# Graph attention with residual and layer norm: the finishing steps of a window moved between slots

### What does this kernel compute?

```python
sent = einsum('ed,dhk->ehk', nodes[senders], Wi) + bi
recv = einsum('ed,dhk->ehk', nodes[receivers], Wj) + bj
x = mish(sent + recv)                       # x * tanh(softplus(x))
logits = einsum('ehk,k->eh', x, a_w) + a_b
maxs = segment_max(logits, receivers)
unnorm = exp(logits - maxs[receivers])
weights = unnorm / segment_sum(unnorm, receivers)[receivers]
out = segment_sum(sent * weights[:, :, None], receivers)
return layernorm(nodes + out)               # over 256, eps 1e-5
```

### What does the change do?

No instruction is added or removed. On VectorE the Newton steps (refine_a to refine_d) move from slot 0 to slot 1, the scaled result from the end of slot 0 to slot 2 between Mish product and clamp, the residual from the end of slot 1 to slot 2 ahead of the selection tiles, the layer-norm statistics and their aggregate from slot 2 to slot 3, and the division by the sum of weights from before the message product to behind it. On ScalarE the logarithm and exponential of the variance move from slot 3 to slot 0 of the next iteration, each one place later.

```diff
--- before.py
+++ after.py
@@ -770,24 +770,24 @@
                                        turned_ps[:, 0:TILES * HEADS].rearrange("p (j h) -> p j h", h=HEADS),
                                        ACT.Exp).then_inc(p_done, 1)
 
-                    b = i.shift(-3)
-                    if g == 3 and b.exists:
-                        act.wait_ge(mv_done, b.count(1, 1))
-                        act.activation(lnv[:, :], mv[:, 1:2], ACT.Ln, bias=eps_sb[:, 0:1]).then_inc(lnv_done, 1)
-
                     if i.exists:
                         act.wait_ge(cut_done, i.count(GROUPS, g + 1))
                         act.activation(e_buf[:, par, :, 0:cols], e_buf[:, par, :, 0:cols], ACT.Square,
                                        bias=1.0).then_inc(sq_done, 1)
 
-                    if g == 3 and b.exists:
-                        act.wait_ge(lnv_done, b.count(1, 1))
-                        act.activation(rs0[:, :], lnv[:, :], ACT.Exp, scale=-0.5).then_inc(rs0_done, 1)
+                    b = i.shift(-4)
+                    if g == 0 and b.exists:
+                        act.wait_ge(mv_done, b.count(1, 1))
+                        act.activation(lnv[:, :], mv[:, 1:2], ACT.Ln, bias=eps_sb[:, 0:1]).then_inc(lnv_done, 1)
 
                     if i.exists:
                         act.wait_ge(sq_done, i.count(GROUPS, g + 1))
                         act.activation(e_buf[:, par, :, 0:cols], e_buf[:, par, :, 0:cols], ACT.Ln,
                                        bias=1.0).then_inc(ln_done, 1)
+                    if g == 0 and b.exists:
+                        act.wait_ge(lnv_done, b.count(1, 1))
+                        act.activation(rs0[:, :], lnv[:, :], ACT.Exp, scale=-0.5).then_inc(rs0_done, 1)
+
                 def body(i):
                     for g in range(GROUPS):
                         slot(i, g)
@@ -1121,9 +1121,13 @@
                     if j.exists:
                         mish(j, h, 1 - par)
 
-                    if g == 0 and fourth.exists:
+                    if g == 1 and fourth.exists:
                         refine_a(fourth.count(1))
-                    if g == 0 and fourth.exists:
+                    if g == 2 and fourth.exists:
+                        dve.wait_ge(y_free, fourth.count(1, 1))
+                        scale_rows(fourth.buf, fourth.count(1))
+
+                    if g == 1 and fourth.exists:
                         refine_b(fourth.count(1))
 
                     if i.exists:
@@ -1134,12 +1138,18 @@
                     if g == 1 and third.exists:
                         dve.wait_ge(out_done, third.count(GROUPS, GROUPS))
                         dve.tensor_scalar(den[:, :], acc_ps[:, D:ROW], 1e-30, None, ALU.max).then_inc(den_done, 1)
-                    if g == 0 and fourth.exists:
+                    if g == 1 and fourth.exists:
                         refine_c(fourth.count(1))
                     if g == 1 and third.exists:
                         dve.wait_ge(den_done, third.count(1, 1))
                         dve.reciprocal(rden[:, :], den[:, :]).then_inc(rden_done, 1)
                     if g == 2 and third.exists:
+                        dve.wait_ge(acc_read, third.count(1, 1))
+                        dve.wait_ge(x_in[third.buf], third.uses(16))
+                        if fourth.exists:
+                            dve.wait_ge(y_done, fourth.count(1, 1))
+                        dve.tensor_tensor(yx[:, :], y[:, :], x_buf[:, third.buf, :], ALU.add).then_inc(yx_done, 1)
+                    if g == 3 and third.exists:
                         dve.wait_ge(yx_done, third.count(1, 1))
                         dve.bn_stats(stats[:, :], yx[:, :]).then_inc(stats_done, 1)
 
@@ -1159,14 +1169,6 @@
                         dve.tensor_tensor_scan(fwd2[:, :], pen_ps[:, 0:P], logit[:, :], carry_ps[:, 0:1],
                                                ALU.add, ALU.max).then_inc(fwd2_done, 1)
 
-                    if g == 1 and third.exists:
-                        dve.wait_ge(rden_done, third.count(1, 1))
-                        dve.tensor_tensor(y[:, :].rearrange("p (h c) -> p h c", h=HEADS),
-                                          acc_ps[:, 0:D].rearrange("p (h c) -> p h c", h=HEADS),
-                                          rden[:, :, None].broadcast_to([P, HEADS, HD]), ALU.mult).then_inc(acc_read, 1)
-                    if g == 0 and fourth.exists:
-                        refine_d(fourth.count(1))
-
                     j, h = behind(i, g, 8)
                     if j.exists:
                         dve.wait_ge(p_done, j.count(1, 1))
@@ -1175,16 +1177,14 @@
                         dve.tensor_tensor(sent, sent, weights[:, :, :, None].broadcast_to([P, width(h), HEADS, HD]),
                                           ALU.mult).then_inc(msg_done, 1)
 
-                    if g == 0 and fourth.exists:
-                        dve.wait_ge(y_free, fourth.count(1, 1))
-                        scale_rows(fourth.buf, fourth.count(1))
                     if g == 1 and third.exists:
-                        dve.wait_ge(acc_read, third.count(1, 1))
-                        dve.wait_ge(x_in[third.buf], third.uses(16))
-                        if fourth.exists:
-                            dve.wait_ge(y_done, fourth.count(1, 1))
-                        dve.tensor_tensor(yx[:, :], y[:, :], x_buf[:, third.buf, :], ALU.add).then_inc(yx_done, 1)
-                    if g == 2 and third.exists:
+                        dve.wait_ge(rden_done, third.count(1, 1))
+                        dve.tensor_tensor(y[:, :].rearrange("p (h c) -> p h c", h=HEADS),
+                                          acc_ps[:, 0:D].rearrange("p (h c) -> p h c", h=HEADS),
+                                          rden[:, :, None].broadcast_to([P, HEADS, HD]), ALU.mult).then_inc(acc_read, 1)
+                    if g == 1 and fourth.exists:
+                        refine_d(fourth.count(1))
+                    if g == 3 and third.exists:
                         dve.wait_ge(stats_done, third.count(1, 1))
                         dve.sem_inc(dve_passed, 1)
                         dve.bn_aggr(mv[:, :], stats[:, :]).then_inc(mv_done, 1)
```

### What does the profiler show before the change?

One profiled execution on the slowest core, in us unless ns is written; L12 is line 12 of the kernel. 1 busy time (PEld: TensorE's weight loads), 2 busy tenths in 40 slices (PEclk: granted clock), 3 DMA queues, 4 the chain that ended last, 5 costly groups with the idle time before them and its releaser, 6 DMA issues.

```text
span 2431.4 us, 59390 instructions
## 1 busy us (share of the span) xinstructions
PE 2279.8 (94%) x17807; PEld 1768.7 (73%) x17807; DVE 2108.2 (87%) x5175; ACT 2047.7 (84%) x2980; POOL 1716.2 (71%) x1829
## 2 busy tenths in 40 slices
PE   3997799999999999999999999999999999999997
PEld 2775577777777777777777777777777777777775
DVE  4776589899899999999998889999998999999987
ACT  1343899999999999999999999999999999999994
POOL 3565777777777777777777777777777777777770
PEclk8998999999999999999999999999999999999999
DMA  6787444444444444444444444444444444444440
GB/s 179 275 296 250 129 128 130 130 128 128 127 127 125 123 126 125 125 123 126 124 126 123 126 124 124 125 126 124 124 124 126 125 124 124 125 126 125 134 119 21
DMA packets 167462, 329.27 MB, mean 135 GB/s; under 512 B 46331, under 2 KB 92001, under 8 KB 167378
## 3 DMA queue, kind: packets, MB, share of 16 engines
q0 software_dynamic: 90208, 252.28, 34.7%
q1 hardware_dynamic: 77202, 76.35, 10.6%
HBM read 273.42 MB, written 56.64 MB: 136 GB/s over the span
## 4 chain that ended last, share of the span: by engine, by line
PE 45%; DVE 29%; ACT 12%; issue 11%; DMA 2%; DVEq 1%; POOL 1%; SPq 0%; POOLq 0%; ACTq 0%
PE pm L951 17%; DVE s_buf L1175 7%; PE z_ps L892 6%; PE z_ps L889 6%; DVE sel L1153 5%; DVE e_buf L1131 5%; ACT e_buf L780 4%; ACT e_buf L789 4%; ACT e_buf L739 4%; PE pm L904 4%; PE pm L925 3%; PE z_ps L849 3%; DVE h_buf L1112 2%; PE pm L941 1%; PE pm L932 1%
## 5 line engine op out<-in xcount | busy, mean ns | idle before, releaser
L658 POOL DMA_INDIRECT s_buf<-sent_rows,src_i x1605 | 1596.3, 995 | 549.2 <-issue 514.6
L951 PE MATMUL pm<-s_buf,sel 128*128 128x264 f32 x3210 | 794.8, 390 | 2.1 <-DVE y L1164 2.1
L1112 DVE SCALAR_TENSOR_TENSOR h_buf<-e_buf,z_ps 128x1024 f32<-128x1024 f32 (+1 forms) x428 | 494.1, 1154 | 184.7 <-ACT e_buf L739 172.4
L951 PEld LDWEIGHTS pm<-s_buf,sel 128*128 128x128 f32 x3210 | 583.6, 192 | 80.3 <-issue 3.2
L892 PE MATMUL z_ps<-selT,r_buf 128*128 128x512 f32 (+1 forms) x1712 | 585.3, 423 | 0.0
L780 ACT ACTIVATE e_buf<-e_buf 128x1024 f32<-128x1024 f32 (+1 forms) x428 | 430.6, 1006 | 146.3 <-DVE e_buf L1131 135.0
L889 PE MATMUL z_ps<-ident,s_buf 128*128 128x128 f32 x3210 | 492.5, 273 | 15.0 <-DVE h_buf L1112 6.8
L1175 DVE TENSOR_TENSOR s_buf<-s_buf,pm 128x1024 f32<-128x1024 f32 (+1 forms) x428 | 487.8, 1140 | 0.2 <-ACT s_buf L769 0.2
L889 PEld LDWEIGHTS z_ps<-ident,s_buf 128*128 128x128 f32 x3210 | 402.5, 141 | 114.1 <-issue 13.1
L739 ACT ACTIVATE e_buf<-e_buf 128x1024 f32<-128x1024 f32 (+1 forms) x428 | 430.1, 1005 | 13.6
L789 ACT ACTIVATE e_buf<-e_buf 128x1024 f32<-128x1024 f32 (+1 forms) x428 | 430.7, 1006 | 10.3
(11 more groups left out here) (108 smaller groups left out, 1517.3 us busy)
## 6 DMA issues: line engine op xcount, KB each, us to landing
r_buf<-received_rows SPq DMA_DIRECT2D x107, 256.0 KB, 2.9
s_buf<-sent_rows,src_i POOLq DMA_INDIRECT x1605
received_rows<-rhl POOLq DMA_DIRECT2D x98, 256.0 KB, 3.3
x_buf<-in_x_dram SPq DMA_DIRECT2D x106, 128.0 KB
out_dram<-y_buf SPq DMA_DIRECT2D x106, 128.0 KB
sent_rows<-sr POOLq DMA_DIRECT2D x98, 128.0 KB, 3.1
xt<-in_x_dram SPq DMA_DIRECT2D x97, 128.0 KB, 3.5
sel<-dst_padded POOLq DMA_DIRECT2D x3, 781.5 KB, 6.1
```

The source lines that it names most:

```text
L658: pool.indirect_dma_start(out=s_buf[:, k, t, 0:D], out_offset=None, in_=s_dram, in_offset=bass.IndirectOffsetOnAxis(ap=src_i[:, k, t:t + 1 ...
L951: last = pe.matmul(acc_ps, sel[:, j.buf, t, :], s_buf[:, j.buf, t, :], start=t == 0, stop=h == GROUPS - 1 and t + GROUPS >= TILES)
L1112: dve.scalar_tensor_tensor(h_buf[:, par, :, 0:w], e_buf[:, par, :, 0:w], 0.5, z_ps[:, par, :, 0:w], ALU.subtract, ALU.mult).then_inc(h_don ...
```

### How long did it take before?

| | before |
|---|---|
| median of 3 runs | 2432.7 us |
| profiled execution, its own time | 2433.01 us |
| span of its profile | 2431.4 us |
| TensorE matmul busy | 2279.8 us, 94% |
| TensorE weight load busy | 1768.7 us, 73% |
| VectorE busy | 2108.2 us, 87% |
| ScalarE busy | 2047.7 us, 84% |
| GpSimd busy | 1716.2 us, 71% |
| granted TensorE clock | 0.987 of full |
| chain that ended last | PE 45%, DVE 29%, ACT 12%, issue 11% |

### What was expected?

A loop through ScalarE and VectorE, about as tight as TensorE, was taken to bound it: slot terms sum to +0.72 us a window, less a fifth, 0.55 by 107 windows, 59 us; predicted 2492 us, range 2456 to 2518.

### What happened to the run time?

Run time went up by 4.7%.

The changed kernel took 2547.6 us (median of 4 runs, 2539.19 to 2554.08) against 2433.1 us before (median of 4): ratio 1.0466, 95% interval 1.0453 to 1.048, 114 us slower. That lies outside the range. The direction and the first of the mechanisms were as forecast, the size was not: 114 us are 1.07 us for each of 107 windows, where 0.55 was predicted.

A forecast was written before the change was run, and what follows sets the result against it.

The forecast's parts named there:

- the first of the mechanisms: Loop through ScalarE and VectorE, about as tight as TensorE: whatever stands between Mish product and clamp lengthens it.
- a fifth off for slack: Taken off the +0.72 us window sum, chiefly where the product waits for TensorE's scores, leaving 0.55 us by 107 windows.
- slot 0: Clamp comes 0.32 us earlier, ScalarE gains the variance's logarithm, estimated 0.1; the loop can't use the spare time.
- slot 1: The first two Newton steps delay the clamp by 0.32 us.
- slot 2: Scaled result ahead of the clamp delays it by nearly its 0.41 us, say 0.37.
- slot 3: Gets statistics and aggregate, about 0.45 us; a wait of perhaps 0.2 takes some up, leaving +0.25.
- the residual ahead of the scans: In slot 2 it stands where statistics (0.42 us) and aggregate leave, at about the statistics' length; no separate term.
- The accumulator released later: Released about 1.1 us later, after the message product; should just begin to touch TensorE.
- The way to the other side: VectorE's waits absorb slots 1 and 2, relieved slot 0 lets the loop catch up: about 2424 us; faster given 0.06.

### Why the prediction had the direction right and the size wrong

**The main cause, and it was forecast.** VectorE and ScalarE run in program order, and one loop through them (Mish product, clamp, square, logarithm, exponential, next product) had no slack in the kernel before. The change put the first two Newton steps in front of slot 1's clamp and the scaled result in front of slot 2's. The median time from product to product rose by 0.35 and 0.43 us there. With both put behind their clamps, and nothing else altered, the kernel took 2468 us instead of 2548: 79 of the 114 us. The scaled result alone was 49 of them. Longer clamps and falls of the clock, told below, went away with the same two edits and are in these figures. The Trainium skill, "PSUM — Partial Sum Buffer", "Engine vs sequencer instructions", says that ScalarE and VectorE work strictly first in, first out; the trace agrees: the clamp of slot 1 began at 1203.34, right behind the second Newton step (start 1203.24), though ScalarE's exponential of z, which writes the clamp's data, had ended at 1202.68.

**What failed is the size of the sum.** The prediction added the slots to +0.72 us a window, which would have been 77 us, and then took a fifth off for slack, chiefly where the product waits for TensorE's scores. The median period rose by 0.94 us and the whole kernel by 1.07 us a window. So three steps failed: the discount of 0.17 us (18 us in all) for slack that the runs don't show, VectorE's waits for the scores in the kernel before having been only 3.3 us in 50 windows (the row below); the clamps, whose own length was taken as unchanged; and TensorE's clock, which was put at nothing. The row of the kernel before, 800 to 1800 us:

```profile
DVE h_buf L1112 <- PE pm L904: 3.3, 13, 0.3
```

The terms, forecast against measured medians:

- slot 0: -0.32 for the clamp that comes earlier and +0.1 for ScalarE's logarithm, -0.22 together; the slot became 0.29 shorter
- slot 1: +0.32; measured +0.35
- slot 2: +0.37; measured +0.43, of which 0.32 was the scaled result and about 0.12 a longer clamp
- slot 3: statistics and aggregate, 0.45 less an assumed wait of 0.2, so +0.25; measured +0.48. With the scaled result put behind its clamp the slot still held both and was 0.29 longer than in the kernel before, so the term for them was about right. The other 0.2 came with the clamp: the slot took 4.97 us in the 51 windows in which its clamp took about 0.77 us, and 4.70 in the 24 in which it took 0.55.

**The longer clamps were missing.** All clamps together took 306.7 us instead of 282.3, 24.4 us more on a loop without slack, and 282.9 with the scaled result behind its clamp. Between 500 and 2100 us 129 of 301 clamps took at least 0.05 us more than their 0.69 or 0.55 us; in 117 of these a gathering instruction of GpSimd ended 0.23 to 0.42 us after the clamp's start. Around the clamps of plain length such an instruction ended either within 0.18 us of the clamp's start or only behind the clamp. In the kernel before 18 of 318 were long, all of them with such an end inside. So the moves had also brought more clamps together with the ends of GpSimd's gathers. That is what the traces show together; no run changed the gathers alone, so what it cost by itself is not measured, and the 24 us are an estimate of the most it can be.

**That the residual ahead of the scans matters was said, but not summed.** The prediction noted that it replaces the statistics there. Replacement wasn't even: the first scan needs scaled result, the longer clamp (or, with the scaled result behind it, a short pause) and residual to pass, where statistics and aggregate had passed before, so product of slot 2 to end of scans grew from 4.79 to 5.13 us, and to 5.26 once the clamps were free. That stretch belongs to a ring: scans, TensorE's slots 3 and 0 (6.22 us), ScalarE's exponential of the weights, slots 0 and 1 of both other engines (about 9 us), product of slot 2. With both clamps free and the residual put behind the scans the kernel took 2445.6 us instead of 2468: 22 of the remaining 34 us. The step from product of slot 2 to the end of the scans became 0.55 us shorter by it, the period only 0.16, so this ring and another path were nearly equal. With the statistics taken out of slot 3 of the 2468 us kernel instead, it took 2461: slot 3 lost 0.28 us and slot 0 gained it back. And with statistics and aggregate back in slot 2 of the changed kernel, slot 3 lost 0.47 us, slot 0 gained 0.44, and the kernel took 2574 us, 26 more, because 30 windows instead of 16 had the fall of the clock. So the slots' lengths can't simply be added when a second ring is nearly as long.

**The accumulator released later** was forecast to begin to touch TensorE, and it hardly did: TensorE idled 4.4 us over the whole run for the division's result, 2.1 us before, and of the 4.4 only 0.35 us, in two waits, lay in mid-run; the rest, like all of the 2.1, came as the pipeline drained.

**The way to the other side** (VectorE's waits absorb the moves, 2424 us) did not happen. VectorE's waits for the exponential were the end of the same loop and grew with it, from 1.4 to 2.6 us a window.

Open: 11 us between the last kernel, 2445.6 us, and 2434.3 us for the kernel before in the same comparison. Slot 3, filled by statistics and aggregate, is one candidate, and the clamps, 8.5 us longer in total than in the kernel before, are another; both are argued and not shown.

### What carries over to other kernels?

In a software pipeline over in-order engines, look first at what stands between the result of one engine and the next instruction that the other waits for. A small instruction there costs its full length in each pass when the loop has no slack, and none of it there one place later: moving 0.41 us of scaled result from in front of the clamp to behind it took 49 us off 2548, with the falls of the clock and the longer clamps that went with it. It can still cost in a second ring, as the residual ahead of the scans did, 22 us. A wait on a row (VectorE waiting for ScalarE) is slack only if it isn't the far end of the loop that is being lengthened; write down every ring that is within a few per cent of the period, with its legs, before taking any of it off.

### What did the runs show of the hardware?

TensorE's clock fell to 0.50 of full speed in mid-run of a kernel that keeps it 92% busy. Behind waits for the scans of 1.07 us in the mean it happened in 16 windows of 107; behind waits of 1.34 us (statistics in slot 2) in 30; behind 0.62 us (before) and 0.81 us (both clamps free) in none, the draining pipeline at the end aside. The length of the wait is not all: with only the scaled result behind its clamp the mean wait was 1.07 us as well, and 6 windows had the fall. It didn't come each time either: at 1297.12 us of the changed kernel's trace a wait of 1.12 us was followed by eight sums at 2.03 us. The runs of the changed kernel scattered more too, 2539 to 2554 us against 2532.6 to 2534.2 with that wait gone.

VectorE's clamp of 128x1024 floats took 0.69 us or up to 0.24 us more, and the long ones stood, in 117 of 129 cases, where a gathering instruction of GpSimd ended 0.23 to 0.42 us into them. A step like the clamp, on a loop without slack, can so change its length when only the order of other instructions changes.
